# Cross attention, experts, narrow attention and a quantised FFN on one core: where the query projection stands in the third part of a unit

## The chip, the cores and the metric

The kernel runs on one core of one Trainium2 chip. The metric is the device time of one execution in microseconds (us); lower is better. Engines are named as in the profile: PE is TensorE (PEld its weight loads), DVE is VectorE, ACT is ScalarE, POOL is GpSimd, SP is SyncE, whose only work here is to issue DMAs.

## What is computed

The input x is 2 x 1024 x 256 in float32, with a context of 2 x 77 x 256. Four sublayers are added to x one after the other: a cross attention with 16 heads of 64, a mixture of 8 experts (top 2) with a shared expert, a narrow cross attention with 16 heads of 16, and an FFN whose activations and weights are quantised. The change lies in the first of them:

```python
def _L0_xattn_ref(x, latents, mask, g1, b1, g2, b2, Wq, Wkv, Wout):
    xn = layer_norm(x, g1, b1)                 # the 77 rows of the context
    ln_lat = layer_norm(latents, g2, b2)       # the 1024 rows of x
    q = ln_lat @ Wq
    kv = jnp.concatenate([xn, ln_lat], axis=1) @ Wkv
    k, v = jnp.split(kv, 2, axis=-1)
    weight = jnp.einsum('bhld,bhnd->bhln', q * scale, k * scale)
    weight = jnp.where(full_mask[:, None, None, :], weight, neg)
    weight = jax.nn.softmax(weight.astype(jnp.float32), axis=-1)
    out = jnp.einsum('bhln,bhnd->bhld', weight, v)
    return out.transpose(0, 2, 1, 3).reshape(b, l, heads * dim_head) @ Wout
```

So each query sees 1024 keys of its own sequence and 77 keys of the context.

## The kernel before

The change lies in `unit_order`, which writes out the order of one unit of `attention_phase`. The phase goes through 8 pairs of heads (`PAIRS`), and each pair through 4 units (`UNITS`): unit j takes the 512 queries number j of the 2048 rows, for both heads of the pair. So there are 32 units. Units 0 and 2 are called even here, units 1 and 3 odd.

A unit has nine tiles of scores, `("s", t)`: eight of 128 keys and a last one, s[8], of the 77 context rows. ACT takes the exponential of each (L675, the last at L677), and `("v", t)` multiplies the result with the values into the bank `po`. Beside these a unit does the side jobs (`SIDE`) that prepare the next unit and finish the one before:

- `max` (16) and `cmax` (2): plain scores of the next unit, reduced by DVE to the maximum of each row (L742, L745). After `cmax` DVE makes the negated maxima `negmax` (L750).
- `turn`: PE transposes `negmax` (L848), DVE copies it into the row `maxrow` (L756), and SP sends the row into `qm` with two DMAs (L565). PE waits for these DMAs (`row_in`, L994) before the first matmul of the next unit.
- `q`: the projection of the queries two units ahead, six matmuls of 512 columns (L840). ACT copies the bank to `qh` (`high`, L642), then DVE subtracts that copy from the bank to get the low half `ql` (L778), and that frees the bank.
- `k` (three, in even units only): the same for keys. The last, k[2], is six matmuls of 78 columns.
- `sum`, `inv`: the sums of the softmax of the unit before and their inverses.
- `out` (4, in two pairs): the product of the unit before with Wout, twelve matmuls a tile for both heads (L883), each pair of jobs into two banks at once. DVE adds it to x, two operations a job (L768).

Every side job takes one of three PSUM banks in turn (`SIDE_BANKS = 3`): the job at place n of the list takes bank n mod 3, and PE may start it when DVE has finished the job that last had this bank. This is `bank_free`:

```python
def bank_free(n):
    last, pairs_ago = user_before(n)
    pe.wait_ge(side_done, p * JOBS + (PRO + last + 1 - JOBS * pairs_ago))
```

Within a unit the job that last had the bank is the one three places earlier. DVE does its jobs in the order of the list and counts each in `side_done`, so a job further on is never counted ahead of one before it. A `cmax` or `out` pair waits for both of its banks before either of its jobs starts.

The same list sets the order of PE, ACT and DVE. PE is in order: what stands behind a waiting matmul waits too. There is no scheduler.

Of the kernel before, what the change touches and what calls it, by code (L numbers as in the profile page):

```python
# [430 lines left out]
UNITS = 4  # L431
# [16 lines left out]
def unit_order(j):  # L448
    m = [("max", i) for i in range(16)]
    s, v = [("s", t) for t in range(NKT)], [("v", t) for t in range(NKT)]  # L450
    k = [[("k", i)] if j % 2 == 0 else [] for i in range(3)]
    out = [("out", i) for i in range(4)]
    first = [s[0], *m[0:2], s[1], *m[2:4], s[2], *m[4:6], *k[0], s[3], *m[6:8], ("sum", 0), *v[0:3]]
    second = [("inv", 0), s[4], *m[8:10], s[5], *m[10:12], *k[1], s[6], *m[12:14], s[7], *m[14:16], *v[3:7]]
    third = [("cmax", 0), ("cmax", 1), s[8], ("turn", 0), *out[0:2], *k[2], ("q", (j + 2) % UNITS), *out[2:4], *v[7:9]]
    return first + second + third


def attention_phase(nc, wraw, wrest, par_in, wout, mask, mask_cols, yh, yl, ctx_h, ctx_l, v_dram, x, ident):
    orders = [unit_order(j) for j in range(UNITS)]  # L460
    plan = [[job for job in order if job[0] in SIDE] for order in orders]
    flat = [job for unit in plan for job in unit]
# [1967 lines left out]
```

## Time and profile before

| | |
|---|---|
| median of 3 runs | 1554.68 us (1552.1 to 1556.76) |
| the profiled execution, its own time | 1555.0 us |
| its span, first to last instruction | 1553.2 us |
| PE busy | 1314.9 us, 85% |
| DVE busy | 997.1 us, 64% |
| ACT busy | 781.1 us, 50% |
| POOL busy | 710.5 us, 46% |
| granted TensorE clock, mean over the span | 0.94 |

The units of the first attention fill the stretch from 107.8 us to about 1020 us of the span. A row of the timeline gives the start in us, the duration in us, the engine, the line, the operation, what it writes and reads, how many instructions are merged in it, and in brackets how long the engine stood idle before it and whose end released it. The duration of a matmul contains its way through the array, so a matmul can start before the end of the one before; the pace of PE is read from the starts.

### The profile page before, as it was taken

What the parts mean: (1) busy time and instruction counts of PE and PEld (TensorE: products, weight loads), DVE (VectorE), ACT (ScalarE), POOL (GpSimd) and SP (SyncE); (2) the same over time, 40 slices, a digit from 0 to 9 for tenths busy, and PEclk for the clock granted to TensorE, in tenths of its full rate; (3) what the DMA queues carried; (4) which work ended last, traced back from release to release, by engine and by line L of the source; (5) the groups of instructions that cost most, each with busy time, mean ns of one, the idle gap of its engine ahead of it and who ended that gap; (6) DMA issues with size and microseconds to landing.
All of it is one profiled execution on the core that took longest, in us unless ns stands there. A gap on an engine that the chain in (4) does not pass through costs nothing. (4 is left out here: it accounts for less than half of the span.)

```text
span 1553.2 us, 22320 instructions
## 1 busy us (share of the span) xinstructions
PE 1314.9 (85%) x8421; PEld 813.6 (52%) x8421; DVE 997.1 (64%) x1794; ACT 781.1 (50%) x1019; POOL 710.5 (46%) x324
## 2 busy tenths in 40 slices
PE   6969999999999999999999999969997666579108
PEld 4735555555555554555555555548665545468108
DVE  6266566666666666666666566673786699575984
ACT  5225455455555554654555545536554443247753
POOL 3417666667577576576675676642001322101000
PEclk9979999999999999999999999979997888789659
DMA  5420000000000000000000000022002000000001
GB/s 202 179 57 1 15 16 1 16 15 1 16 16 1 15 16 1 16 16 11 5 16 16 1 16 1 1 108 75 1 1 95 1 1 1 1 0 0 0 1 55
DMA packets 38171, 39.15 MB, mean 25 GB/s; under 512 B 2606, under 2 KB 34714, under 8 KB 38068
## 3 DMA queue, kind: packets, MB, share of 16 engines
q1 hardware_dynamic: 38068, 37.75, 7.3%
q8 instruction: 67, 1.10, 0.3%
q14 instruction: 36, 0.29, 0.1%
HBM read 26.49 MB, written 11.12 MB: 24 GB/s over the span
## 5 line engine op out<-in xcount | busy, mean ns | idle before, releaser
L619 POOL TENSOR_TENSOR att_acc<-att_acc,att_probs 128x1024 f32<-128x1024 f32 (+1 forms) x224 | 532.1, 2375 | 84.8 <-ACT att_probs L675 44.5
L742 DVE TENSOR_REDUCE att_mx<-att_side 128x1 f32<-128x512 f32 x528 | 339.8, 685 | 78.0 <-PE att_side L844 71.6
L675 ACT ACTIVATE att_probs<-att_sc 128x1024 f32<-128x1024 f32 x256 | 259.2, 1025 | 101.2 <-PE att_sc L900 99.6
L912 PE MATMUL att_po<-att_probs,att_v 128*64 128x512 f32 (+1 forms) x1152 | 268.4, 601 | 0.0
L614 POOL TENSOR_TENSOR att_acc<-att_probs 128x1024 f32<-128x1024 f32 x32 | 76.4, 2386 | 243.1 <-ACT att_probs L675 243.1
L912 PEld LDWEIGHTS att_po<-att_probs,att_v 128*64 128x64 f32 (+1 forms) x1152 | 74.1, 136 | 134.9 <-issue 119.2
L844 PE MATMUL att_side<-att_kh,att_qh 64*128 64x512 f32 x528 | 123.3, 454 | 18.0 <-DVE att_mx L742 16.9
L768 DVE SCALAR_TENSOR_TENSOR res_x<-att_side,att_o_inv,res_x 128x256 f32<-128x256 f32 x264 | 115.6, 479 | 31.5 <-PE att_side L883 21.3
L900 PE MATMUL att_sc<-att_qh,att_kh 64*128 64x512 f32 (+1 forms) x576 | 127.3, 430 | 1.0 <-ACT att_probs L675 1.0
L900 PE MATMUL att_sc<-att_qh,att_kl 64*128 64x512 f32 (+1 forms) x576 | 116.7, 393 | 0.0
L900 PE MATMUL att_sc<-att_ql,att_kh 64*128 64x512 f32 (+1 forms) x576 | 115.9, 390 | 0.0
L683 ACT ACTIVATE att_sc<-att_mlaid 128x1024 f32<-128x1024 f32 x96 | 96.1, 1022 | 6.2 <-ACT att_probs L675 0.4
L844 PEld LDWEIGHTS att_side<-att_kh,att_qh 64*128 64x128 f32 x528 | 54.6, 185 | 81.9 <-DVE att_mx L742 76.2
L677 ACT ACTIVATE att_probs<-att_sc,att_mcol 77x1024 f32<-77x1024 f32 x32 | 35.5, 1110 | 110.9 <-PE att_sc L900 110.9
L745 DVE TENSOR_REDUCE att_mx<-att_side 128x4 f32<-128x312 f32 x66 | 28.8, 478 | 93.2 <-PE att_side L871 93.2
L2335 PE MATMUL ffn_pm<-ffn_wt_h,res_yh 128*128 128x256 f32 x96 | 28.6, 298 | 66.3 <-DVE res_yl L2282 66.3
L900 PE MATMUL att_sc<-att_qm,att_onesr 64*128 64x512 f32 x384 | 81.4, 408 | 1.5 <-DVE att_ql L778 1.5
L663 ACT ACTIVATE att_mlaid<-att_sc 128x1024 f32<-128x1024 f32 x32 | 32.8, 1026 | 89.3 <-PE att_sc L900 89.3
L840 PE MATMUL att_side<-res_yh,att_wh 128*128 128x512 f32 x136 | 61.9, 455 | 16.2 <-ACT att_wl L633 13.3
L1628 POOL TENSOR_TENSOR nar_pr<-nar_pr,nar_tot 128x1232 f32<-128x1232 f32 x16 | 36.0, 2248 | 84.8 <-DVE nar_tot L1789 84.8
L1226 ACT ACTIVATE moe_hidden<-moe_pup 128x512 bf16<-128x512 f32 (+1 forms) x96 | 50.0, 594 | 46.9 <-PE moe_pup L1463 46.9
L2062 POOL PARTITION_ALL_REDUCE ffn_scale<-ffn_peak x5 | 2.1, 426 | 154.0 <-DVE ffn_peak L2199 123.6
(325 smaller groups left out, 2627.2 us busy)
## 6 DMA issues: line engine op xcount, KB each, us to landing
v_scratch<-val_vs SPq DMA_DIRECT2D x16, 512.0 KB
att_v<-v_scratch SPq DMA_DIRECT2D x16, 512.0 KB
moe_raw<-w_upT SPq DMA_DIRECT2D x2, 1408.0 KB
res_x<-x SPq DMA_DIRECT2D x4, 512.0 KB, 5.2
moe_raw<-w_downT SPq DMA_DIRECT2D x2, 1024.0 KB, 6.2
out<-res_x SPq DMA_DIRECT2D x4, 512.0 KB, 3.0
att_qm<-att_maxrow SPq DMA_DIRECT2D x66, 2.0 KB
wv_raw<-L_xattn_Wkv SPq DMA_DIRECT2D x1, 1024.0 KB
```

The lines of the kernel that those rows point to most:

```text
L614: nc.gpsimd.tensor_tensor(a[:, :, :], probs[(j * NKT) % PSLOTS][:, :, :], slot[:, :, :], ALU.add).then_inc(acc_done, 2)
L619: nc.gpsimd.tensor_tensor(a[0:rows, :, :], a[0:rows, :, :], slot[0:rows, :, :], ALU.add).then_inc(acc_done, 1)
L675: nc.scalar.activation(dst, src, ACT.Exp).then_inc(exp_done, 1)
L683: nc.scalar.activation(sc[(j * NKT + under) % 2][:, :, :], mlaid[:, :, :], ACT.Copy).then_inc(laid, 1)
L742: nc.vector.tensor_reduce(mx[:, 4 * head + tile, half:half + 1], bank[:, :], AX.X, ALU.max).then_inc(side_done, 1)
L768: last = nc.vector.scalar_tensor_tensor(out=x[:, tile + at, :], in0=bank[:, at * D:(at + 1) * D], scalar=o_inv[:, 4 * head + local + at:4 ...
L840: last = pe.matmul(bank[:, 0:w], wt[:, k, s, :], rhs, start=(m == 0), stop=(m == 5))
L844: last = pe.matmul(bank[:, :], qh[unit % 2][rows, tile * P:(tile + 1) * P], kh[kslot][rows, half * TB:(half + 1) * TB], start=True, stop=True)
L900: last = pe.matmul(dst[0:rows, h, :], kk[rows_of[h], cols], qq[rows_of[h], :], start=(m == 0 and (spread or not under)), stop=(m == len(te ...
L912: last = pe.matmul(po[rows_of[h], :], v[j // 2][0:rows, t, rows_of[h]], pr[0:rows, h, :], start=(t == 0), stop=(t == NKT - 1), skip_group_ ...
L1226: nc.scalar.activation(hidden[n % 2][0:HR[i], i, :], pup[i][0:HR[i], :], ACT.Relu).then_inc(relu_done, 1)
L1628: nc.gpsimd.tensor_tensor(p, p, tot[n % 2][:, :].unsqueeze(2).to_broadcast([P, H1, C]), ALU.mult).then_inc(norm_done, 1)
```

## The change

The job `q` is taken from between the two pairs of outputs and put between s[8] and `turn`. Nothing is added or removed.

```diff
--- before.py
+++ after.py
@@ -452,7 +452,7 @@
     out = [("out", i) for i in range(4)]
     first = [s[0], *m[0:2], s[1], *m[2:4], s[2], *m[4:6], *k[0], s[3], *m[6:8], ("sum", 0), *v[0:3]]
     second = [("inv", 0), s[4], *m[8:10], s[5], *m[10:12], *k[1], s[6], *m[12:14], s[7], *m[14:16], *v[3:7]]
-    third = [("cmax", 0), ("cmax", 1), s[8], ("turn", 0), *out[0:2], *k[2], ("q", (j + 2) % UNITS), *out[2:4], *v[7:9]]
+    third = [("cmax", 0), ("cmax", 1), s[8], ("q", (j + 2) % UNITS), ("turn", 0), *out[0:2], *k[2], *out[2:4], *v[7:9]]
     return first + second + third
 
 
```

Since the banks follow the places of the list, the move also changes which job each of them waits for.

On PE, third part of the first odd unit (u = 1), a piece of the difference where the query projection (L840) arrives; L900 are the scores s[8], L848 is the turn:

```order
 L900 MATMUL att_sc<-att_ql,att_kh 77x512 x2
 L900 MATMUL att_sc<-att_qh,att_kl 77x512 x2
+L840 MATMUL att_side<-res_yh,att_wh 128x512
+L840 MATMUL att_side<-res_yl,att_wh 128x512
+L840 MATMUL att_side<-res_yh,att_wl 128x512
+L840 MATMUL att_side<-res_yh,att_wh 128x512
+L840 MATMUL att_side<-res_yl,att_wh 128x512
+L840 MATMUL att_side<-res_yh,att_wl 128x512
 L848 MATMUL att_side<-res_ident,att_negmax 8x128
 L883 MATMUL att_side<-att_wop_h,att_o_h 128x256 x2
```

Six matmuls of 512 columns now stand ahead of the turn. On the same engine a little later, where they leave, between the first and the second pair of outputs (L883):

```order
 L883 MATMUL att_side<-att_wop_h,att_o_l 128x256 x2
 L883 MATMUL att_side<-att_wop_l,att_o_h 128x256 x2
-L840 MATMUL att_side<-res_yh,att_wh 128x512
-L840 MATMUL att_side<-res_yl,att_wh 128x512
-L840 MATMUL att_side<-res_yh,att_wl 128x512
-L840 MATMUL att_side<-res_yh,att_wh 128x512
-L840 MATMUL att_side<-res_yl,att_wh 128x512
-L840 MATMUL att_side<-res_yh,att_wl 128x512
 L883 MATMUL att_side<-att_wop_h,att_o_h 128x256 x2
 L883 MATMUL att_side<-att_wop_h,att_o_l 128x256 x2
```

In an odd unit nothing is left between the two pairs. On DVE, third part of an even unit:

```order
 L745 TENSOR_REDUCE att_mx<-att_side 128x4 x2
 L750 TENSOR_REDUCE att_negmax<-att_mx 128x8
-L756 CAST att_maxrow<-att_side 8x128
-L768 SCALAR_TENSOR_TENSOR res_x<-att_side,att_o_inv,res_x 128x256 x4
-L778 TENSOR_TENSOR att_kl<-att_side,att_kh 128x78
-L778 TENSOR_TENSOR att_ql<-att_side,att_qh 128x512
+L778 TENSOR_TENSOR att_ql<-att_side,att_qh 128x512
+L756 CAST att_maxrow<-att_side 8x128
+L768 SCALAR_TENSOR_TENSOR res_x<-att_side,att_o_inv,res_x 128x256 x4
+L778 TENSOR_TENSOR att_kl<-att_side,att_kh 128x78
```

The low half of the queries now comes ahead of the copy of the row of maxima (L756) and of the additions of the outputs to x (L768). ACT's copy of the queries (L642) moves ahead of that of k[2] in even units; SP and POOL keep their order.

## Rows read from the trace of the kernel before

**Rows 1.** The page, part 1: busy us (share) xinstructions of each engine.
```profile
PE 1314.9 (85%) x8421; PEld 813.6 (52%) x8421; DVE 997.1 (64%) x1794; ACT 781.1 (50%) x1019; POOL 710.5 (46%) x324
```

**Rows 2.** Windows, all units: us, busy PE PEld DVE ACT POOL, clock, DMA, GB/s.
```profile
107.80:1020.00 912.20, 864.22 (x5632) 467.38 (x5632) 567.18 (x1080) 483.85 (x569) 608.46 (x256) 1.00 0.03 10
```

**Rows 3.** Waits from 107.8 to 1020: us in total, times, longest.
```profile
ACT att_mlaid L663 <- PE att_sc L900: 89.3, 32, 3.1
...
PE att_side L848 <- DVE att_negmax L750: 17.3, 32, 0.6
...
PE att_side L883 <- DVE res_x L768: 6.2, 16, 0.4
```

**Rows 4.** Timeline of PE, third part of an odd unit and start of the next.
```profile
614.28 0.40 PE L900 MATMUL att_sc<-att_qh,att_kl 64*77 64x512 f32 x2
615.20 0.27 PE L848 MATMUL att_side<-res_ident,att_negmax 128*8 128x128 f32 x1 [0.53 <-DVE att_negmax L750]
615.44 0.38 PE L883 MATMUL att_side<-att_wop_h,att_o_h 64*128 64x256 f32 x2
...
616.35 0.50 PE L840 MATMUL att_side<-res_yh,att_wh 128*128 128x512 f32 x1
...
618.37 0.39 PE L883 MATMUL att_side<-att_wop_h,att_o_h 64*128 64x256 f32 x2 [0.37 <-DVE res_x L768]
...
621.15 0.50 PE L900 MATMUL att_sc<-att_qm,att_onesr 64*128 64x512 f32 x2
```

**Rows 5.** Timeline of DVE and of ACT, the same odd unit.
```profile
615.51 0.28 DVE L756 CAST att_maxrow<-att_side 8x128 fp32r<-8x128 f32 x1 [0.45 <-PE att_side L848]
616.41 1.85 DVE L768 SCALAR_TENSOR_TENSOR res_x<-att_side,att_o_inv,res_x 128x256 f32<-128x256 f32 x4 [0.63 <-PE att_side L883]
618.73 0.69 DVE L778 TENSOR_TENSOR att_ql<-att_side,att_qh 128x512 fp32r<-128x512 f32 x1 [0.46 <-ACT att_qh L642]
...
618.03 0.60 ACT L642 ACTIVATE att_qh<-att_side 128x512 fp32r<-128x512 f32 x1 [2.21 <-PE att_side L840]
```

**Rows 6.** Timeline of PE and of DVE, third part of an even unit.
```profile
644.63 0.39 PE L900 MATMUL att_sc<-att_qh,att_kl 64*77 64x512 f32 x2
645.57 0.27 PE L848 MATMUL att_side<-res_ident,att_negmax 128*8 128x128 f32 x1 [0.55 <-DVE att_negmax L750]
645.77 0.38 PE L883 MATMUL att_side<-att_wop_h,att_o_h 64*128 64x256 f32 x2
...
647.71 0.50 PE L840 MATMUL att_side<-res_yh,att_wh 128*128 128x512 f32 x1 [0.17 <-DVE res_x L768]
...
648.74 0.39 PE L840 MATMUL att_side<-res_yl,att_wh 128*128 128x512 f32 x1
648.97 0.40 PE L840 MATMUL att_side<-res_yh,att_wl 128*128 128x512 f32 x1
649.30 0.39 PE L883 MATMUL att_side<-att_wop_h,att_o_h 64*128 64x256 f32 x2
...
646.78 1.85 DVE L768 SCALAR_TENSOR_TENSOR res_x<-att_side,att_o_inv,res_x 128x256 f32<-128x256 f32 x4 [0.63 <-PE att_side L883]
...
650.11 0.69 DVE L778 TENSOR_TENSOR att_ql<-att_side,att_qh 128x512 fp32r<-128x512 f32 x1 [1.32 <-ACT att_qh L642]
```

**Rows 7.** Timeline, end of the work ahead of the units, and their first matmul.
```profile
103.78 0.28 DVE L756 CAST att_maxrow<-att_side 8x128 fp32r<-8x128 f32 x1 [0.55 <-PE att_side L848]
103.97 0.63 PE L840 MATMUL att_side<-res_yl,att_wh 128*128 128x512 f32 x1
...
104.40 0.63 PE L840 MATMUL att_side<-res_yh,att_wl 128*128 128x512 f32 x1
...
107.79 0.50 PE L900 MATMUL att_sc<-att_qm,att_onesr 64*128 64x512 f32 x2 [1.48 <-DVE att_ql L778]
```

**Rows 8.** Windows, behind the last unit, columns as in rows 2.
```profile
1020.50:1024.70 4.20, 2.33 (x27) 1.48 (x28) 2.40 (x6) 0.45 (x1) 0.00 (x0) 1.00 0.00 0
1024.70:1028.00 3.30, 1.00 (x12) 0.71 (x8) 2.33 (x6) 0.00 (x0) 0.00 (x0) 0.51 0.00 0
```

## The prediction

> **What bounds the kernel now.** I read the page first: PE is busy for 85% of the span, DVE for 64% [rows 1]. These shares mix four sublayers, so I took the windows next. In the 912.2 us of the 32 units PE is busy for 864.2 us, 95%, at a granted clock of 1.00, the higher of its two levels (2.4 GHz); DVE has 567.2 us, ACT 483.9 and POOL 608.5 [rows 2]. The others wait for PE: ACT stands still 89.3 us for the first scores of a unit alone, 32 times [rows 3]. So a hole or a filled hole on PE in the third part of a unit moves everything behind it.
>
> The table of waits shows two holes of PE in this part: 17.3 us over 32 units ahead of the turn, for the negated maxima, and 6.2 us in the 16 odd units ahead of the second pair of outputs, for DVE's additions of the first pair [rows 3]. The timelines show them in place: an odd unit has 0.53 us ahead of the turn and 0.37 us at 618.37 [rows 4]; an even unit has 0.55 us ahead of the turn and 0.17 us ahead of the queries [rows 6].
>
> **What the move does.** PE's own work stays the same. What changes is which job waits for which bank. Count the places from the first cmax as 0. Before, in an odd unit: cmax 0 and 1, turn 2, outputs 3 and 4, queries 5, outputs 6 and 7. The first pair needs the banks of the two cmax, which DVE has long read. After: queries 2, turn 3, outputs 4 and 5, outputs 6 and 7. Place 5 has the bank of place 2. So **the first pair of outputs now waits until DVE has made the low half of the queries**, and that stands behind PE's six matmuls, ACT's copy and DVE's subtraction. The second pair (6, 7) has the banks of the turn and of the first output. In an even unit k[2] is place 6 and the second pair is 7 and 8: it needs the banks of both first outputs.
>
> **Odd unit, step by step.**
> 1. The last matmul of s[8] starts at 614.28. From a last 512-column matmul to the next job PE takes 0.33 us where nothing is waited for (648.97 to 649.30) [rows 6]. The bank of the queries was that of the last max, long free. So the queries start at 614.61 and the 0.53 us ahead of the turn is filled.
> 2. From their first matmul to ACT's copy it is 616.35 to 618.03, the copy takes 0.60, the subtraction starts at 618.73 and takes 0.69 [rows 4, 5]: 3.07 us in all. ACT's last exponential is over by then and DVE has nothing else, so the bank is free at 617.68.
> 3. The turn goes through at about 616.1. Then PE stands. From DVE's end to PE's start it is 0.11 us (618.26 to 618.37) [rows 4, 5]: the first pair starts at 617.79, where it was 615.44.
> 4. DVE's additions start 0.97 us behind the first output matmul (615.44 to 616.41) and take 1.85 for four [rows 4, 5]: they start at 618.76. The second pair needs the first output's two only, 0.93 us: 619.69, plus 0.11 is 619.80. It was 618.37. **Loss 1.43 us.** (Filling the two holes has been counted in it, since the sum goes from s[8] to the second pair.)
>
> **Even unit.** Queries at 644.63 + 0.33 = 644.96; from them to the end of the subtraction it is 647.71 to 650.80, 3.09 us: 648.05; first pair at 648.16, where it was 645.77. Additions 1.01 us later (645.77 to 646.78), at 649.17; all four are needed, 1.85: 651.02, and the second pair starts at 651.13 [rows 6]. k[2] goes in between and is hidden in this hole. It was 649.30. **Loss 1.83 us.**
>
> 16 x (1.43 + 1.83) = **52 us**. Behind the second pair come the last two value tiles and the next unit. DVE finishes the second additions about as far ahead of the next maxima as now, as both shift together. ACT waits for PE there. I find no slack that would give it back.
>
> **Edits costed at nothing.** The row of maxima: its copy on DVE stands behind the low half, so it ends at 617.68 + 0.06 + 0.28 = 618.02 instead of 615.79 [rows 5], and SP issues its two DMAs that much later. Ahead of the first unit the copy ended at 104.06 and the first matmul started at 107.79, released by DVE's subtraction, not by the row [rows 7]; so copy to landing takes 3.73 us at most. The next odd-to-even start would be 621.15 + 1.43 = 622.58, 4.56 us behind the copy. The row stays hidden with 0.8 us or more to spare; what hides it is the very wait of the outputs, and if that wait went the row would be next. The value loads on SP follow PE's count of values and have a whole pair of time. POOL keeps its order and has 304 us idle in this stretch [rows 2].
>
> **The clock.** PE is granted 1.00 through all units [rows 2]: waits of 0.5 and 0.4 us don't lower it. After the change, between the end of the queries at about 616.0 and the second pair at 619.80 PE has the turn (0.27) and the first pair (about 0.97): 1.2 of 3.8 us. In the even unit it has k[2] too: about 2.1 of 4.8 us. The nearest row is behind the last unit: with PE busy for 2.33 of 4.20 us, matmuls parted by waits for DVE, the grant fell from 1.00 to 0.51, the lower level (1.2 GHz), at 1024.7 [rows 8]. Both new holes are emptier than that. So I expect falls, but not in every unit: the odd hole is far emptier than the row, the even one hardly. Bounds are 0 and 32 falls; I take half of the odd units and a quarter of the even ones, 12. The price: at the lower level a 512-column matmul follows the last after 0.43 us (103.97 to 104.40) instead of 0.23 (648.74 to 648.97) [rows 6, 7], so lower-level time is nearly half lost. Ahead of the first unit dense work began at about 103.4 and was at the higher pace again by 107.79. The lower bound of a fall is the second pair of outputs alone, about 0.6 us; the upper is 2, half of those 4 us. I take 1.5: 12 x 1.5 = **18 us**.
>
> In the Trainium skill, the page "TensorE: Matmul & The Clock Gate", section "A second HAM failure mode: psum-queue depth-cycling", says that a kernel that cycles through PSUM banks lets PE idle briefly between groups of matmuls often enough for its clock to go up and down. Rows 2 don't bear that out for the waits as they are; rows 8 do for longer ones. By that rule the clock would fall in each of the 32 units: the third rival.
>
> **Sum.** 1555.0 (the profiled execution, 0.3 above the median of 1554.68) + 52 + 18 = **1625 us**.
>
> **The rivals.**
> - *The forecast* (1625): PE holds for the low half, and the clock falls in some units. Chance 0.57.
> - *The clock holds*: the holes are too short to count. For it: 912 us without a fall. Against: rows 8. 1555 + 52 = 1607 us. Chance 0.28.
> - *The clock falls in every unit*, 32 x 1.5 = 48: 1655 us. For it: both holes are emptier than the row. Against: the values and scores around them are dense. Chance 0.07.
> - *Nothing moves*: if DVE set the pace, PE's new wait would fall into its idle time: 1555 us. DVE's 62% against PE's 95% in this stretch speaks against it [rows 2]. Chance 0.04.
> - *Faster*: one mechanism, the queries fill the hole ahead of the turn and the first pair does not have to wait for them. Its place is the bank of place 5, and it decides at the moment when the turn is through (616.1 to 616.3): if the bank of the queries were free by then, both holes would be gone, 16 x (0.53 + 0.37 + 0.55 + 0.17) = 26 us, 1529 us. Against it: copy and subtraction alone take 1.39 us from 618.03 to 619.42 [rows 5] behind the last query matmul, and the turn covers 0.3 of it. Only a bank count other than three places would save it. Chance 0.04.
>
> That the change isn't carried out as it reads I exclude: the order of PE and DVE shows it in all units.
>
> **How the numbers follow.** The predicted time is that of the likeliest case, 1625. The range has to take in the case without falls, 1607, with some 7 us for the loss per unit (0.2 us either way in 32 units), and upwards 25 falls or so: 1600 to 1650. It leaves out the two cases at the bottom and part of the third rival. About 0.3% is what a measurement of this kernel can tell from no change, 4.7 us: faster 0.04, same 0.04, slower 0.92.
>
> **What would show it right or wrong.** In the waits of the changed kernel the turn's 17.3 us for the maxima is gone; a new entry has the first output matmul (L883) waiting for DVE's low half of the queries (L778), 32 times, some 1.3 to 1.5 us each; the wait of L883 for the additions (L768) grows from 6.2 us to some 1 us in every unit. The start of a unit is not released by the row's DMA. The granted clock between the first and the last unit falls below 1.00, with matmuls of 512 columns at 0.43 us in stretches behind the third part. It would be wrong if the first pair starts right behind the turn, if a unit gets longer by other than 1.4 (odd) and 1.8 (even) where the clock stays up, if the next unit waits for the row of maxima, or if the clock stays at 1.00.

## The result and the profile after

| | before | after |
|---|---|---|
| median | 1554.56 us (1552.1 to 1556.76, 4 runs) | 1641.64 us (1640.73 to 1644.33, 4 runs) |
| ratio to before, 95% interval | | 1.0563 [1.0543, 1.0584] |
| span of the profiled execution | 1553.2 us | 1642.5 us |
| granted clock, mean over the span | 0.94 | 0.917 |

The change costs 87 us. 1625 was forecast, with a range of 1600 to 1650. The direction, the place and the bank wait were as forecast. The sum had two terms: the hold, which is the time that PE stands longer ahead of the outputs, was right, and the clock was half of what it became. One of the four executions of the fifth experiment below took 1828 us at a granted clock of 0.71, a slower state of the chip, and its ratio is taken from the other three.

All 32 units, before against after, as in [rows 2]. The window of after ends within two matmuls of the same place of the program; us, busy PE PEld DVE ACT POOL, granted clock, DMA share, GB/s:

```profile
107.80:1104.80 997.00, 894.85 (x5630) 485.96 (x5632) 564.02 (x1080) 484.70 (x569) 607.86 (x256) 0.96 0.03 9
```

The stretch is about 85 us longer, with DVE, ACT and POOL within 4 us of their busy time before. PE's busy time grew by 31 us with the same matmuls, and the clock is 0.96 where it was 1.00. So PE both waits more and works slower.

The waits of the changed kernel in the same stretch, to be held against [rows 3]:

```profile
ACT att_mlaid L663 <- PE att_sc L900: 190.8, 32, 6.9
...
PE att_side L883 <- DVE att_ql L778: 45.4, 32, 1.4
...
PE att_side L883 <- DVE res_x L768: 34.5, 32, 1.2
```

The wait of the turn for the negated maxima (17.3 us) is gone. New is a wait of the first outputs for the low half of the queries, in each unit, 1.42 us. The wait for the additions went from 6.2 us in 16 units to 34.5 us in 32. So 17 us of waiting were filled and 74 us were made (45.4, and 28.3 more for the additions).

The third part of an odd unit on PE, after, to be held against [rows 4]:

```profile
660.29 0.40 PE L900 MATMUL att_sc<-att_qh,att_kl 64*77 64x512 f32 x2
660.62 0.51 PE L840 MATMUL att_side<-res_yh,att_wh 128*128 128x512 f32 x1
...
662.11 0.27 PE L848 MATMUL att_side<-res_ident,att_negmax 128*8 128x128 f32 x1
663.80 0.39 PE L883 MATMUL att_side<-att_wop_h,att_o_h 64*128 64x256 f32 x2 [1.42 <-DVE att_ql L778]
...
665.76 0.39 PE L883 MATMUL att_side<-att_wop_h,att_o_h 64*128 64x256 f32 x2 [0.98 <-DVE res_x L768]
...
668.54 0.50 PE L900 MATMUL att_sc<-att_qm,att_onesr 64*128 64x512 f32 x2
```

From the last matmul of s[8] to the first pair it is 3.51 us, to the second 5.47. The prediction had 3.51 and 5.52. DVE and ACT in the same unit, to be held against [rows 5]:

```profile
663.00 0.69 DVE L778 TENSOR_TENSOR att_ql<-att_side,att_qh 128x512 fp32r<-128x512 f32 x1 [1.94 <-ACT att_qh L642]
663.61 0.27 DVE L756 CAST att_maxrow<-att_side 8x128 fp32r<-8x128 f32 x1
...
662.31 0.60 ACT L642 ACTIVATE att_qh<-att_side 128x512 fp32r<-128x512 f32 x1 [0.46 <-PE att_side L840]
```

DVE sits idle for 1.94 us, then makes the low half, and the turn's row comes behind it, 4.66 us ahead of the next unit (663.88 to 668.54). No unit is released by the row's DMA.

An even unit on PE, after, to be held against [rows 6]:

```profile
629.89 0.39 PE L900 MATMUL att_sc<-att_qh,att_kl 64*77 64x512 f32 x2
630.21 0.51 PE L840 MATMUL att_side<-res_yh,att_wh 128*128 128x512 f32 x1
...
633.41 0.39 PE L883 MATMUL att_side<-att_wop_h,att_o_h 64*128 64x256 f32 x2 [1.42 <-DVE att_ql L778]
...
636.35 0.55 PE L883 MATMUL att_side<-att_wop_h,att_o_h 64*128 64x256 f32 x2 [1.17 <-DVE res_x L768]
636.64 0.48 PE L883 MATMUL att_side<-att_wop_h,att_o_l 64*128 64x256 f32 x2
636.86 0.48 PE L883 MATMUL att_side<-att_wop_l,att_o_h 64*128 64x256 f32 x2
...
637.90 2.87 PE L912 MATMUL att_po<-att_probs,att_v 128*64 128x512 f32 x8
```

Here the second pair starts 6.46 us behind s[8] (6.50 forecast), and then its matmuls follow at 0.22 us instead of 0.12, and the last two value tiles take 2.87 us instead of 1.94. The windows show why; same columns as above:

```profile
629.70:636.30 6.60, 4.06 (x31) 2.79 (x27) 3.62 (x10) 1.94 (x3) 3.12 (x2) 1.00 0.00 1
```
```profile
636.30:639.70 3.40, 3.35 (x18) 1.92 (x20) 1.75 (x5) 0.00 (x0) 0.00 (x0) 0.52 0.00 0
448.70:458.90 10.20, 9.61 (x40) 5.52 (x42) 3.67 (x9) 2.70 (x4) 0.00 (x0) 0.50 0.00 0
```

In this unit PE is still granted 1.00 while it stands in the two holes, and the clock falls to the lower level (1.2 GHz) as the second pair starts. What pays is the dense work behind. In this execution there is such a fall in each of the 16 even units and none begins in an odd one: 12 last 3.4 us, as in the first of the last two windows, and 4 last 10.2, as in the second, which reaches well into the next unit. The trace's record of the clock puts the starts of the 16 falls between 0.8 us ahead of the second pair, so inside the hole, and 0.6 us behind its start. The 4 long ones are those that begin earliest, 0.5 to 0.8 us ahead of it (at 199.5 us, for one, with the second pair at 200.30).

The length of a unit, from one start of ACT's copy L663 to the next (medians of the timeline): even 30.90 before and 34.16 us after, odd 26.46 and 27.84. Summed over the 31 intervals the even ones lost 57.9 us and the odd ones 25.6, 83.5 in all. Another 1 us or so is the last unit's; the three later sublayers took 4 us more in this execution, with nothing changed in them. In the executions below they vary between 521 and 527 us around the 524 of before, so I give no cause for it.

### The profile page after: what moved, and what is told of

It reads as the page before. It is cut to its first block and busy times, and to the rows that moved or that the text cites. A ratio compares the mean times of both kernels' runs of the same rounds, so it can differ in the third digit from the quotient of the medians.

```text
span 1642.5 us, 22320 instructions
## 1 busy us (share of the span) xinstructions
PE 1352.1 (82%) x8421; PEld 836.8 (51%) x8421; DVE 993.7 (60%) x1794; ACT 782.0 (48%) x1019; POOL 708.6 (43%) x324
## 5 line engine op out<-in xcount | busy, mean ns | idle before, releaser
L912 PE MATMUL att_po<-att_probs,att_v 128*64 128x512 f32 (+1 forms) x1152 | 287.5, 636 | 0.0
L768 DVE SCALAR_TENSOR_TENSOR res_x<-att_side,att_o_inv,res_x 128x256 f32<-128x256 f32 x264 | 115.6, 479 | 62.0 <-PE att_side L883 53.3
L912 PEld LDWEIGHTS att_po<-att_probs,att_v 128*64 128x64 f32 (+1 forms) x1152 | 78.1, 144 | 146.6 <-issue 133.0
L900 PE MATMUL att_sc<-att_qh,att_kh 64*128 64x512 f32 (+1 forms) x576 | 128.8, 436 | 1.0 <-ACT att_probs L675 1.0
L663 ACT ACTIVATE att_mlaid<-att_sc 128x1024 f32<-128x1024 f32 x32 | 32.8, 1025 | 190.8 <-PE att_sc L900 190.8
L900 PE MATMUL att_sc<-att_qh,att_kl 64*128 64x512 f32 (+1 forms) x576 | 118.6, 400 | 0.0
L900 PE MATMUL att_sc<-att_ql,att_kh 64*128 64x512 f32 (+1 forms) x576 | 117.8, 397 | 0.0
L883 PE MATMUL att_side<-att_wop_h,att_o_h 64*128 64x256 f32 x264 | 50.0, 353 | 80.9 <-DVE att_ql L778 45.4
L900 PE MATMUL att_sc<-att_qm,att_onesr 64*128 64x512 f32 x384 | 83.6, 419 | 1.5 <-DVE att_ql L778 1.5
L883 PEld LDWEIGHTS att_side<-att_wop_h,att_o_h 64*128 64x128 f32 x264 | 31.4, 205 | 97.9 <-DVE att_ql L778 57.8
L840 PE MATMUL att_side<-res_yh,att_wh 128*128 128x512 f32 x136 | 62.1, 457 | 13.5 <-ACT att_wl L633 13.4
```

The source lines that it names most:

```text
L768: last = nc.vector.scalar_tensor_tensor(out=x[:, tile + at, :], in0=bank[:, at * D:(at + 1) * D], scalar=o_inv[:, 4 * head + local + at:4 ...
L840: last = pe.matmul(bank[:, 0:w], wt[:, k, s, :], rhs, start=(m == 0), stop=(m == 5))
L883: last = pe.matmul(side[slots[h]][:, tile * D:(tile + 1) * D], o[rows_of[h], local * P:(local + 1) * P], w[rows_of[h], :], start=(tile == ...
L900: last = pe.matmul(dst[0:rows, h, :], kk[rows_of[h], cols], qq[rows_of[h], :], start=(m == 0 and (spread or not under)), stop=(m == len(te ...
L912: last = pe.matmul(po[rows_of[h], :], v[j // 2][0:rows, t, rows_of[h]], pr[0:rows, h, :], start=(t == 0), stop=(t == NKT - 1), skip_group_ ...
```

## The experiments

Each is the kernel before with another `third`, but for the one with the unread matmuls; only the new lines are shown. "Before" in the ratios is the same kernel run beside them on the same chip, with medians of 1552.7 to 1556.8 us, so times of different experiments compare to some 4 us. q stands for `("q", (j + 2) % UNITS)`.

**Odd units only.**

```diff
+    if j % 2 == 1:
+        third = [("cmax", 0), ("cmax", 1), s[8], q, ("turn", 0), *out[0:2], *k[2], *out[2:4], *v[7:9]]
```

> The queries are moved ahead of the turn in the odd units only; even units are as before. My theory: each odd unit loses 1.4 us to the hold of the first output pair, 16 x 1.4 = 22 us over before (about 1577 us), and nothing else, with the clock at 1.00 through the units: in the changed kernel all 16 falls of the granted clock began in the hole of an even unit, the longer one. Rival: the odd hole, which is the emptier one (1.2 of 3.8 us busy), brings falls of its own once the even units bring none; then up to 16 falls of about 1.5 us come on top, 1585 to 1601 us.

Measured: 1581.92 us, ratio 1.0177 [1.0143, 1.0212]. The unit intervals grew by 25.2 us, the odd ones from 26.46 to 27.83 in the median, the even ones by nothing. The clock was 0.99: it fell in 3 of the 16 odd units for 3.4 us, and each of these was another 1.6 us longer. So the odd hole does bring falls, but few. The theory held for the hold and its "nothing else" was wrong.

**Even units only.**

```diff
+    if j % 2 == 0:
+        third = [("cmax", 0), ("cmax", 1), s[8], q, ("turn", 0), *out[0:2], *k[2], *out[2:4], *v[7:9]]
```

> The queries are moved in the even units only. My theory: 16 x 1.8 = 29 us for the hold, and falls of the clock in the hole of the even units, up to 16 of about 1.5 us: 1584 to 1608 us, with all 16 if the even hole alone brings them. Rival: the falls of the changed kernel need both holes together; then the clock stays at 1.00 and the time is 1584 us.

Measured: 1625.7 us, ratio 1.0459 [1.0423, 1.0495], above the range of the theory and far above the rival. The clock fell in all 16 even units, and in 8 of them for 10.2 us instead of 3.4:

```profile
138.20:148.40 10.20, 9.53 (x40) 5.51 (x42) 3.75 (x9) 2.63 (x4) 0.00 (x0) 0.50 0.00 1
```

That makes 109 us at the lower level against 82 in the changed kernel. Half of the change brings 71 us and the other half 27: together more than the whole. The falls are what doesn't add up. Here too the long ones begin early: all 8 of them 0.7 to 1.4 us ahead of the second pair of outputs, all 8 short ones 0.6 to 1.0 us behind its start. Why they begin where they do no run shows.

**Work in the holes that nobody reads.** The changed kernel, with this in `side_job`; the matmuls write a bank that is already free, and the outputs overwrite it:

```diff
                         bank_free(n)
+                        if kind == "out":
+                            for _ in range(4 if i == 0 else 3):
+                                pe.matmul(side[n % SIDE_BANKS][:, :], yh[:, 0, 0:P], yh[:, 1, 0:TB], start=True, stop=True)
                         if kind in PAIRED and i % 2 == 0:
                             bank_free(n + 1)
```

> The changed kernel, with matmuls that nobody reads put into the two holes: four of 512 columns into the bank of the first output of the first pair (already free), three ahead of the second pair. They take 0.9 and 0.7 us of holes of 1.0 to 1.5 us, so they delay nothing or hardly. My theory, hold and clock are two separate costs: the clock stays at 1.00 through the units and what is left is the hold, 16 x (1.4 + 1.8) = 52 us over before, about 1606 us. Rival, the whole 87 us is the hold of the banks and the lower clock falls in idle time that costs nothing: the time stays at 1640 us with the clock at 1.00.

Measured: 1604.95 us, ratio 1.032 [1.0285, 1.0354], so the kernel does more work and is 37 us faster than the changed one. All units:

```profile
107.80:1068.00 960.20, 920.05 (x5856) 502.93 (x5856) 564.10 (x1080) 484.12 (x569) 609.20 (x256) 1.00 0.03 9
```

224 more matmuls, the clock at 1.00, and the stretch 36.8 us shorter than that of the changed kernel. The odd interval is 27.77 us, the even one 32.61: +1.31 and +1.71 against before, the hold alone. The rival, that the lower clock costs nothing, is out. This splits the 87 us: about 50 hold (ratio 1.032), about 37 clock.

**Both holes filled with value tiles.**

```diff
+    third = [("cmax", 0), ("cmax", 1), s[8], q, ("turn", 0), v[7], *out[0:2], *k[2], v[8], *out[2:4]]
```

> The changed kernel with the last two value tiles moved from the end of the unit into the two holes: v[7] between the turn and the first outputs, v[8] ahead of the second pair. My theory: the bank chain (queries, copy, subtraction, first outputs, additions) sets when the second pair starts, 1.4 us later than before in an odd unit and 1.8 in an even one, and behind it 1.9 us of values are gone; so an odd unit gets 0.4 us shorter than before and an even one stays about equal, the clock stays at 1.00: about 1548 us, and the 87 us are gone without touching the place of the queries. Rival: the values cost their time wherever they stand, since DVE or the row of maxima then holds the next unit: 1570 us or more.

Measured: 1573.24 us, ratio 1.011 [1.0075, 1.0146]. The clock is 1.00 from 116 us, in the first unit, to the last one, and 68 of the 87 us are gone, but it isn't faster than before as I had it. The time is that of the rival, and so is its cause, as far as DVE goes. From the first cmax to the next unit it is 7.23 us in an odd unit, 0.62 less than before, and 8.21 in an even one, 0.20 less; but the first two parts of the unit behind got longer, by 0.5 us behind an odd unit and by 1.0 behind an even one. The waits and the place:

```profile
PE att_side L844 <- DVE res_x L768: 25.7, 31, 0.8
```
```profile
606.97 0.50 PE L844 MATMUL att_side<-att_kh,att_qh 64*128 64x512 f32 x2 [0.84 <-DVE res_x L768]
```

The first `max` of a unit may start only when DVE has done all side jobs of the unit before. With both value tiles gone from the end, PE comes to it before DVE has added the last outputs. I had left that wait out.

**The queries behind the turn.**

```diff
+    third = [("cmax", 0), ("cmax", 1), s[8], ("turn", 0), q, *out[0:2], *k[2], *out[2:4], *v[7:9]]
```

> The queries stand between the turn and the first pair of outputs, so that the first pair takes the banks of the second cmax and of the turn and is not held for the queries' bank; only DVE's order (low half of the queries ahead of the additions) is left of the change. My theory: the chain counts, wherever the hole lies. From the turn at 615.20 on, queries at 615.44, low half done 3.07 us later at 618.51, two additions 619.45, second pair at about 619.56 against 618.37: 1.2 us an odd unit, and by the same steps 1.5 us an even one: 16 x 2.7 = 43 us over before with the clock at 1.00, about 1600 us, and up to 20 us more if the clock falls in the single hole of about 1.8 us. Rival, the loss of the change comes from the hold of the first pair's bank: without that hold the time is within 10 us of before.

Measured: 1619.4 us, ratio 1.043 [1.0406, 1.0455]. The first pair isn't held, as its banks are free, and still three quarters of the loss are there. The wait has moved to the second pair, up to 2 us each:

```profile
PE att_side L883 <- DVE res_x L768: 44.3, 32, 2.0
```

An odd third part takes 8.85 us from cmax to the next unit, 1.0 more than before (1.2 expected); the clock fell 12 times, 44 us at the lower level, and was 0.97 over the units. So the bank of the first pair is the smaller part of the hold: with it 1.38 us in an odd unit, without it 1.0. Two things are left, and no run parts them. DVE serves its jobs in order, and the low half stands ahead of the additions. And PE comes to the first pair later and has no queries left to do while DVE adds. An odd unit of this run gives an estimate: its first pair starts at 649.28, so the additions could start 0.97 us later (the step of the prediction), at 650.25, and they start at 650.88, behind the low half (650.09 to 650.78). So DVE's order makes about 0.6 of the 1.0 us.

**v[7] in the first hole, and in the second.**

```diff
+    third = [("cmax", 0), ("cmax", 1), s[8], q, ("turn", 0), v[7], *out[0:2], *k[2], *out[2:4], v[8]]
```

> The changed kernel with v[7] between the turn and the first outputs; v[8] stays at the end. The second pair starts when it did in the changed kernel, and behind it one value tile (0.93 us) less is left: 1.4 - 0.9 = 0.5 us an odd unit, 1.8 - 0.9 = 0.9 an even one, 22 us over before: about 1578 us if the fuller first hole keeps the clock at 1.00. If the second hole alone brings the falls of the even units, 16 falls of 2.3 us come on top: about 1613 us. In the fourth experiment filling both holes left 0.4 us an odd unit and 0.3 to 0.9 an even one, with a new wait of the next unit's first maxima for DVE's additions; here that wait should be gone or nearly so, and the time about the same as there.

```diff
+    third = [("cmax", 0), ("cmax", 1), s[8], q, ("turn", 0), *out[0:2], *k[2], v[7], *out[2:4], v[8]]
```

> The changed kernel with v[7] ahead of the second pair of outputs instead of between the turn and the first pair; v[8] at the end. The chain and so the loss without the clock is that of the sixth experiment, 1.4 - 0.9 and 1.8 - 0.9 us, 22 us over before. That one filled the first hole and the clock still fell in the units. Theory: the second hole, with the thin matmuls of k[2] ahead of it, is what brings the falls of the even units; filled, the clock stays at 1.00 and the time is about 1577 us. Rival: either hole alone is enough; then falls stay and the time is 1600 us or more.

Measured: first hole 1611.23 us, ratio 1.0369 [1.0332, 1.0406], clock 0.95; second hole 1580.78 us, ratio 1.0176 [1.0153, 1.0199], clock 0.99. The latter, up to 1038 us, which is in its last unit (the units end at about 1049):

```profile
107.80:1038.00 930.20, 860.77 (x5569) 464.20 (x5569) 559.35 (x1068) 482.20 (x568) 599.82 (x253) 0.99 0.04 10
```

The same tile, the same chain, and 30 us between them. Where the clock stays up the third parts are alike in both, 8.35 and 8.36 us in odd units, 9.35 and 9.34 in even ones. With the first hole filled there are still 14 falls and 82 us at the lower level, as much as in the changed kernel; with the second filled there are three short falls, 10 us. So it is the second hole of the even units that decides whether the clock falls; the first, though longer, hardly counts by itself. That the six thin matmuls of k[2] ahead of it matter, as the theory has it, isn't shown: no run leaves them out, and they and the longer second hole (1.17 us against 0.98) both set an even unit apart from an odd one.

**The kernel before with a value tile ahead of the turn**, the queries where they were: in all units, in all units with v[8] ahead of the second pair too, and in odd units only.

```diff
+    third = [("cmax", 0), ("cmax", 1), s[8], v[7], ("turn", 0), *out[0:2], *k[2], q, *out[2:4], v[8]]
```
```diff
+    third = [("cmax", 0), ("cmax", 1), s[8], v[7], ("turn", 0), *out[0:2], *k[2], q, v[8], *out[2:4]]
```
```diff
+    if j % 2 == 1:
+        third = [("cmax", 0), ("cmax", 1), s[8], v[7], ("turn", 0), *out[0:2], *k[2], q, *out[2:4], v[8]]
```

> The kernel before, with the queries where they were and v[7] between s[8] and the turn. It fills the 0.53 us ahead of the turn with 0.93 us of work that frees no bank late and asks nothing of DVE. The turn moves back by 0.4 us and the end of the unit loses 0.93: 0.5 to 0.6 us gained in each of 32 units, about 17 us: 1538 us, clock 1.00 through the units. Rival: the row of maxima or DVE's additions, both 0.4 us later while the next unit starts 0.5 earlier, take the gain back: 1550 us or more.

> As the one before, and v[8] between the queries and the second pair of outputs, where an odd unit has 0.37 us of waiting. By the hole alone it would gain 16 x 0.37 = 6 us more, 1532 us. My theory from the fourth experiment: with no value tile left at the end, the next unit's first maxima wait for DVE's additions of the second pair, which end about 3 us behind its start while the maxima come 2.3 us behind it; that costs 0.7 us a unit and the version is slower than the one before by up to 20 us, 1538 to 1558 us.

> v[7] ahead of the turn in odd units only, the rest as before. In the seventh experiment the third part became 0.46 us shorter in every unit, but the first two parts of the odd units, which follow an even unit, 0.5 us longer, with a new wait of the first maxima for DVE's additions. Theory: an odd unit's third part gains 0.46 us and the even unit behind it gives nothing back: 16 x 0.46 = 7 us, 1546 us. Rival: the loss in front of a unit comes whenever the value tile is gone from the end of the one before; then the gain is near zero, 1553 us.

| | median | ratio to before | stretch of the 31 intervals (before 885.9) |
|---|---|---|---|
| v[7], all units | 1548.17 us | 0.9967 [0.9949, 0.9985] | 879.5 us |
| v[7] and v[8] | 1561.22 us | 1.0051 [1.0033, 1.0069] | 888.5 us |
| v[7], odd units | 1548.97 us | 0.9969 [0.9953, 0.9985] | 879.2 us |

In the first each third part is 0.46 us shorter, as expected. But the first two parts of the odd units, which follow an even one, are 0.5 us longer, 19.11 against 18.61. At their start stands

```profile
593.41 0.50 PE L844 MATMUL att_side<-att_kh,att_qh 64*128 64x512 f32 x2 [0.26 <-DVE res_x L768]
```

the wait of the fourth experiment again; the maxima of DVE come later, and PE's weight loads for the next ones wait 3.8 us more for them in all (71.6 against 67.8). So half of the gain is given back, by DVE's additions as the rival had it, and my 1538 was too good. With both tiles moved the wait is there in 31 units and the version is slower than before, a little beyond the 1538 to 1558 I gave. In the third, only the units that don't give it back are changed: 16 x 0.46 = 7 us expected, 6.7 in the intervals. Both first and third beat the kernel before by 4 to 5 us, about 0.3%, and can't be told apart.

## Why the prediction came out as it did

1. *PE sets the pace.* Right: PE's delays went through to the end of the units; the copy L663 on ACT waited 101.5 us more (190.8 against 89.3).
2. *The banks.* Right: the first pair waits for the low half of the queries, 32 times. The fifth experiment adds that the bank is the smaller part: without that hold 1.0 of the 1.38 us of an odd unit are lost just the same, by DVE's order and by PE having no work left between the pairs.
3. *The hold, 1.43 and 1.83 us, 52 in all.* Right: with the clock kept up 1.31 and 1.71 us were measured, and 50 us by the ratio (44 to 55). In the changed kernel itself the odd interval grew by 1.38, and in both kinds of unit the steps from s[8] to the second pair held to 0.05 us.
4. *The row of maxima stays hidden.* Right: 4.66 us ahead of the next unit, never the releaser.
5. *The clock, 12 falls at 1.5 us, 18 us.* This is the step that failed in size: 16 falls and 37 us. The term was mis-sized twice. I spread the falls by how empty the holes are and gave half of the odd units and a quarter of the even ones; it was all of the even and none of the odd. And I priced each at 1.5 us with an upper bound of 2; 12 did cost about that (an even third part with a short fall is 11.80 us, with the clock kept up 10.14: 1.7), but the 4 of 10.2 us cost 4.1 each, 2.5 in their own unit (12.62 against 10.14) and 1.6 in the next (20.2 us for its first two parts against 18.6). 12 x 1.7 and 4 x 4.1 make the 37. Over all, 82 us at the lower level cost 36.5 us of the intervals (83.5 less the 47.0 of the third experiment), 0.45 for each, which agrees with the price from [rows 6, 7] of nearly half. That the result lies in the range is luck in part: the range left room for some 25 falls at 1.5 us, which is as much as these 16 cost, but not for the reason it gave.
6. *The rival with a fall in every unit* (1655) was 13 us above the result and the forecast 17 below, so the truth lay between the two, a little nearer to that rival, which had a chance of 0.07. In the Trainium skill, page "TensorE: Matmul & The Clock Gate", section "A second HAM failure mode: psum-queue depth-cycling", stands the rule that short idle times of PE between groups of matmuls can be enough to send its clock up and down. The trace bears it out for the even units (a fall in each of 16) and not for the odd ones (none of 16 in the changed kernel, 3 of 16 in the first experiment).
7. *Nothing moves, faster.* Both out. The queries did fill the hole ahead of the turn, but the chain behind them came 1.4 us too late for the outputs.

What stays open: why some falls begin earlier and last 10.2 us instead of 3.4, and why the even units of the changed kernel fall without exception while the odd ones of the first experiment do so in 3 of 16. The trace shows the state of the clock, not why it changes.

## What to carry to other kernels

Filling a wait of the tensor engine with work is worth something only if that work asks nothing early of the engine that answers. The projection filled 0.5 us and put its copy and subtraction in front of all that DVE had to give back; a value tile, which needs neither a bank of the ring nor DVE, filled the same hole and gained 4 to 5 us; only behind even units the gain was given back, as the next unit came too early for DVE's last additions. With a ring of banks, count three places back for every job after a move, and then look at the in-order engine that frees them. And a new hole can have two prices: its length, and a lower clock for the dense work behind it; a few matmuls that nobody reads tell the two apart.

## What the runs showed of the hardware

- Added matmuls made the changed kernel faster: 224 more on TensorE in waits of 1.0 to 1.4 us, 37 us less, granted clock 1.00 instead of 0.96.
- The clock fell around the end of the second hole, from 0.8 us ahead of the second pair's start to 0.6 behind it, and not in the first, longer one. In the even unit shown, 6.6 us with PE busy for 4.06 were at 1.00, and the lower level met the work behind, whose 256-column matmuls followed at 0.22 us instead of 0.12.
- The falls came at about the same place of every second unit through the whole stretch, 16 of 16. The 12 that began 0.5 us or more ahead of the second pair (changed kernel and second experiment) lasted 10.2 us, the 20 that began later 3.4. Moving one value tile of 0.93 us from the first hole to the second took 30 us off (1611 to 1581), by the clock.
